# First layer's expert tiles of a vision tower: stationary weights, a first product that comes out turned, and rows split 128 and 64

## The edit

- The first product has the weights as the stationary operand and the turned rows as the moving one, so the hidden layer comes out with hidden units on the partitions: six blocks of 128 units by 128 rows. No turning follows, and no copy of it.
- The 192 features are split into 128 and 64. The weights of the 64 lie for even blocks on partitions 0 to 63 and for odd blocks on 64 to 127. The scattered row carries its last 64 features twice (272 numbers per row in place of 208), so that the turned rows hold them on both halves. GpSimd writes the second copy with a further normalisation of 64 columns per row block.
- GpSimd copies the tile's 128x768 weights to one of two fixed places, and VectorE its 128x384 half-row weights and 128x6 bias.
- The bias goes in with the gelu, which is now six instructions of 128x128 per tile. The second product waits for each of them in turn.
- Turned rows, first product, hidden layer and second product have two PSUM or SBUF places each, and the order on TensorE is: turn rows t+2, first product t+1, second product t.

```diff
--- before.py
+++ after.py
@@ -45,7 +45,10 @@
 CAP1 = NTOK + TS
 NT = (N_IMG * TOK * K0 - E0) // TS + E0
 NT1 = (N_IMG * TOK * K1 - E1) // TS + E1
-ROW0 = D + 2 * E0
+KA = 128
+KH = D - KA
+DX = D + KH
+ROW0 = DX + 2 * E0
 ROW1 = D + 2 * E1
 NX0 = 4
 NY = 4
@@ -228,16 +231,20 @@
         bet_t = sb("bet_t", [128, D])
 
 
-        w1_t = arena1[:, 0:E0 * 2 * F0].rearrange("p (e k f) -> p e k f", e=E0, k=2)
+        w1_t = arena1[:, 0:E0 * F0]
+        w1h_t = arena1[:, E0 * F0:E0 * F0 + E0 * F0 // 2]
+        w_at = E0 * F0 + E0 * F0 // 2
+        w1s = [arena1[:, w_at + n * F0:w_at + (n + 1) * F0] for n in range(2)]
+        w1hs = [arena1[:, w_at + 2 * F0 + n * F0 // 2:w_at + 2 * F0 + (n + 1) * F0 // 2] for n in range(2)]
+        assert w_at + 3 * F0 <= A1_END
+        b1_t = sb("b1_t", [128, E0 * FB0])
         at2_[0] = 0
         w2_t = part([E0, FB0, D])
         xt0 = [part([2, TS]) for _ in range(2)]
         xin0 = [part([ROW0]) for _ in range(NX0)]
         scratch_at = at2_[0]
-        hg = part([F0])
-        hTt = part([FB0, TS])
+        hT0 = [part([FB0, TS]) for _ in range(2)]
         yt0 = [part([D]) for _ in range(4)]
-        yb0 = [part([D]) for _ in range(2)]
         assert at2_[0] <= FREE2
         at2_[0] = scratch_at
         thr0 = part([THR1])
@@ -257,7 +264,9 @@
         rf2_0 = part([NT])
         assert at2_[0] <= scratch_at + 2 * F0
         b2_t = arena0[:, 0:E0 * D]
-        gt0 = slots("gt0", [128, 1])
+        yb0 = [arena0[:, (E0 + n) * D:(E0 + n + 1) * D] for n in range(2)]
+        b1c = slots("b1c", [128, FB0])
+        gt0 = [sb(f"gt0_{n}", [128, 1]) for n in range(4)]
         dst0 = [sb(f"dst0_{n}", [128, 1], u32) for n in range(4)]
         rows_x0 = nc.dram_tensor("rows_x0", (XROWS0, ROW0), fp32).ap()
         rows_y0 = nc.dram_tensor("rows_y0", (NTOK * K0 + 2 * E0 * TS, D), fp32).ap()
@@ -721,12 +732,16 @@
                     g = 2 * r + s
                     op = pool.tensor_scalar(xr0[g % 4][0:R, 0:D], h[0:R, g, :], mv0[0:R, g, 0:1], rs0[0:R, g:g + 1],
                                             ALU.subtract, ALU.mult)
+                for s in range(2):
+                    g = 2 * r + s
+                    op = pool.tensor_scalar(xr0[g % 4][0:R, D:DX], h[0:R, g, KA:D], mv0[0:R, g, 0:1], rs0[0:R, g:g + 1],
+                                            ALU.subtract, ALU.mult)
                 op.then_inc(s_row0, 1)
 
             def dispatch0(r):
                 pool.wait_ge(s_rv0, rv0(r, "wrec"))
                 for s in range(2):
-                    op = pool.tensor_scalar(xr0[(2 * r + s) % 4][0:R, D:D + E0], craw0[0:R, s, :], wrec0[0:R, s:s + 1], None,
+                    op = pool.tensor_scalar(xr0[(2 * r + s) % 4][0:R, DX:DX + E0], craw0[0:R, s, :], wrec0[0:R, s:s + 1], None,
                                             ALU.mult)
                 op.then_inc(s_rp0, 1)
                 pool.wait_ge(s_rv0, rv0(r, "scan"))
@@ -793,7 +808,19 @@
                 if 0 <= r < NP:
                     choose0(r)
 
+            def expert_weights0(t):
+                e = pool.value_load(etab0[0:1, t:t + 1], min_val=0, max_val=E0 - 1)
+                if t >= 2:
+                    pool.wait_ge(s_hp, t - 1)
+                pool.tensor_copy(w1s[t % 2], w1_t[:, bass.ds(e * F0, F0)]).then_inc(s_w1s, 1)
+
+            pool.wait_ge(s_tab0, TAB0)
+            pool.wait_ge(s_w1, 16 * (E0 + 2))
+            expert_weights0(0)
+            expert_weights0(1)
             for t in range(NT):
+                if t + 2 < NT:
+                    expert_weights0(t + 2)
                 pool.wait_ge(s_dst0, t + 1)
                 pool.wait_ge(s_yt0, t + 1)
                 pool.indirect_dma_start(rows_y0, bass.IndirectOffsetOnAxis(dst0[t % 4][:, :], 0),
@@ -1080,15 +1107,18 @@
 
             def gelu(t):
                 act.wait_ge(s_hp, t + 1)
-                if t:
-                    act.wait_ge(s_hTp, t)
-                act.activation(hg[:, :].rearrange("p (b f) -> p b f", b=2), ps[:, 1:3, 0:F0 // 2], ACT.Gelu).then_inc(s_hg, 1)
+                act.wait_ge(s_b1c, t + 1)
+                if t >= 2:
+                    act.wait_ge(s_yp, t - 1)
+                for m in range(FB0):
+                    act.activation(hT0[t % 2][:, m, :], bank[1 + 2 * (t % 2) + m % 2][:, m // 2 * TS:(m // 2 + 1) * TS], ACT.Gelu,
+                                   bias=b1c[t % 2][:, m:m + 1]).then_inc(s_hg, 1)
 
             def gated0(t):
                 act.wait_ge(s_yb0, t + 1)
                 if t >= 4:
                     act.wait_ge(s_ys0[t % 4], 16 * (t // 4))
-                act.activation(yt0[t % 4][:, :], yb0[t % 2][:, :], ACT.Copy, scale=gt0[t % 2][:, :]).then_inc(s_yt0, 1)
+                act.activation(yt0[t % 4][:, :], yb0[t % 2][:, :], ACT.Copy, scale=gt0[t % 4][:, :]).then_inc(s_yt0, 1)
 
             for t in range(NT):
                 gelu(t)
@@ -1515,36 +1545,42 @@
                 dve.wait_ge(s_tTp, t + 1)
                 if t >= 2:
                     dve.wait_ge(s_hp, t - 1)
-                dve.tensor_copy(xt0[t % 2][0:HW, :, :], bank[0][0:HW, 0:2 * TS].rearrange("p (k r) -> p k r", k=2)).then_inc(s_tT, 1)
-
-            def tile_hidden0(t):
-                dve.wait_ge(s_hTp, t + 1)
-                if t:
-                    dve.wait_ge(s_yp, t)
-                dve.tensor_copy(hTt.rearrange("p (b m) r -> p b (m r)", b=2), ps[:, 3:5, 0:3 * TS]).then_inc(s_hT, 1)
-
-            def tile_out0(t):
+                dve.tensor_copy(xt0[t % 2].rearrange("p k r -> p (k r)"), bank[(0, 7)[t % 2]][:, 0:2 * TS]).then_inc(s_tT, 1)
+
+            def tile_expert0(t):
                 e = dve.value_load(etab0[0:1, t:t + 1], min_val=0, max_val=E0 - 1)
+                if t >= 2:
+                    dve.wait_ge(s_hg, FB0 * (t - 1))
+                dve.tensor_copy(b1c[t % 2][:, :], b1_t[:, bass.ds(e * FB0, FB0)]).then_inc(s_b1c, 1)
+                if t >= 2:
+                    dve.wait_ge(s_hp, t - 1)
+                dve.tensor_copy(w1hs[t % 2], w1h_t[:, bass.ds(e * (F0 // 2), F0 // 2)]).then_inc(s_w1hs, 1)
                 dve.wait_ge(s_xi0[t % NX0], 16 * (t // NX0 + 1))
+                if t >= 4:
+                    dve.wait_ge(s_yt0, t - 3)
+                dve.tensor_copy(gt0[t % 4][:, :], xin0[t % NX0][:, bass.ds(e + DX, 1)]).then_inc(s_gt0, 1)
+                if t >= 4:
+                    dve.wait_ge(s_ys0[t % 4], 16 * (t // 4))
+                dve.tensor_copy(dst0[t % 4][:, :], xin0[t % NX0][:, bass.ds(e + (DX + E0), 1)]).then_inc(s_dst0, 1)
+                return e
+
+            def tile_out0(t, e):
                 if t >= 2:
                     dve.wait_ge(s_yt0, t - 1)
-                dve.tensor_copy(gt0[t % 2][:, :], xin0[t % NX0][:, bass.ds(e + D, 1)]).then_inc(s_gt0, 1)
-                if t >= 4:
-                    dve.wait_ge(s_ys0[t % 4], 16 * (t // 4))
-                dve.tensor_copy(dst0[t % 4][:, :], xin0[t % NX0][:, bass.ds(e + (D + E0), 1)]).then_inc(s_dst0, 1)
-                dve.wait_ge(s_gt0, t + 1)
                 dve.wait_ge(s_yp, t + 1)
-                dve.tensor_tensor(yb0[t % 2][:, :], bank[5][:, 0:D], b2_t[:, bass.ds(e * D, D)], ALU.add).then_inc(s_yb0, 1)
-
+                dve.tensor_tensor(yb0[t % 2][:, :], bank[5 + t % 2][:, 0:D], b2_t[:, bass.ds(e * D, D)], ALU.add).then_inc(s_yb0, 1)
+
+            dve.wait_ge(s_w1, 16 * (E0 + 2))
+            experts = {}
             tile_rows0(0)
+            experts[0] = tile_expert0(0)
             tile_rows0(1)
-            tile_hidden0(0)
-            for t in range(1, NT):
-                if t + 1 < NT:
-                    tile_rows0(t + 1)
-                tile_hidden0(t)
-                tile_out0(t - 1)
-            tile_out0(NT - 1)
+            experts[1] = tile_expert0(1)
+            for t in range(NT):
+                if t + 2 < NT:
+                    tile_rows0(t + 2)
+                    experts[t + 2] = tile_expert0(t + 2)
+                tile_out0(t, experts[t])
 
             dve.wait_ge(s_w4, 3 * 16)
 
@@ -2084,38 +2120,36 @@
 
             def rows_in(t):
                 pe.wait_ge(s_xi0[t % NX0], 16 * (t // NX0 + 1))
-                if t:
-                    pe.wait_ge(s_tT, t)
+                if t >= 2:
+                    pe.wait_ge(s_tT, t - 1)
                 for k in range(2):
-                    tr = pe.transpose(bank[0][0:HW, k * TS:(k + 1) * TS], xin0[t % NX0][:, k * HW:(k + 1) * HW], ident[:, :])
+                    tr = pe.transpose(bank[(0, 7)[t % 2]][:, k * TS:(k + 1) * TS], xin0[t % NX0][:, k * KA:(k + 1) * KA], ident[:, :])
                 tr.then_inc(s_tTp, 1)
 
-            def hidden(t, e):
+            def hidden(t):
                 pe.wait_ge(s_tT, t + 1)
-                if t:
-                    pe.wait_ge(s_hg, t)
-                for b in range(2):
-                    for k in range(2):
-                        mm = pe.matmul(bank[1 + b][:, 0:F0 // 2], xt0[t % 2][0:HW + k, k, :],
```

(99 more changed lines are left out.)

## The program it belongs to

```python
def _L0_ffn_ref(x, router_w, router_b, w1, b1, w2, b2, gamma, beta):
    B, N, D, E, K = (4, 1024, 192, 8, 2)
    H = 4 * D
    logits = jnp.einsum('bnd,de->bne', x, router_w) + router_b
    topv, topi = jax.lax.top_k(logits, K)
    w = jax.nn.softmax(topv.astype(jnp.float32), axis=-1).astype(x.dtype)
    onehot = (topi[..., None] == jnp.arange(E)).astype(x.dtype)
    we = jnp.einsum('bnk,bnke->bne', w, onehot)
    out = jnp.zeros_like(x)
    for e in range(E):
        h = jax.nn.gelu(jnp.einsum('bnd,dh->bnh', x, w1[e]) + b1[e], approximate=False)
        y_e = jnp.einsum('bnh,hd->bnd', h, w2[e]) + b2[e]
        out = out + y_e * we[..., e:e + 1]
    y = x + out
    mu = jnp.mean(y, axis=-1, keepdims=True)
    var = jnp.mean((y - mu) ** 2, axis=-1, keepdims=True)
    return (y - mu) * jax.lax.rsqrt(var + LN_EPS) * gamma + beta
...
    h = h + _L0_attn_ref(_layernorm(h, axis=-1), ...)
    h = h + _L0_ffn_ref(_layernorm(h, axis=-1), ...)
```

## Where the time went without the edit

| | |
|---|---|
| time, median of 3 | 1261.67 us (1259.9 to 1267.59) |
| the profiled execution: its own time, its span | 1268.55 us, 1266.6 us |
| busy, share of the span | TensorE 84%, its weight loads 71%, VectorE 47%, GpSimd 39%, ScalarE 31% |
| granted TensorE clock, mean; in the expert loop from 400 to 550 us | 0.879; 1.00 |
| expert loop, 350 to 590 us, x43: gelu of 128x768 | 811 ns |
| the same: gate, 128x192, ScalarE | 455 ns |
| the same: VectorE copy of the turned 128x768 | 957 ns |
| the same: GpSimd scatter | 961 ns |

### One profiled run, no edit

The page is one execution under the profiler, slowest core; times in us unless marked ns, Lnnn a source line. Parts: engine busy times, 40 slices in busy tenths (PEclk is TensorE's granted clock), DMA queues, the critical chain, the costliest instruction groups (busy, mean ns, idle before and its releaser), DMA issues.

```text
span 1266.6 us, 22952 instructions
## 1 busy us (share of the span) xinstructions
PE 1063.6 (84%) x6733; PEld 903.4 (71%) x6733; DVE 591.5 (47%) x2018; ACT 387.8 (31%) x1303; POOL 498.5 (39%) x829
## 2 busy tenths in 40 slices
PE   5899999997399999994789999888986576899940
PEld 2898899886277777773678887777876475788830
DVE  3344545554223333332456666545543124566646
ACT  1122223222022222221255564344452010344420
POOL 0123455454411111111232345565666463366630
PEclk9987889886589999997799998888897697899975
DMA  6221312244401111115000000200020012455546
GB/s 215 68 72 59 105 59 68 70 114 124 108 24 36 40 40 40 40 37 137 23 11 12 12 21 30 89 25 26 26 63 29 22 44 80 123 140 140 140 132 200
DMA packets 49933, 90.05 MB, mean 71 GB/s; under 512 B 12245, under 2 KB 36130, under 8 KB 49399
## 3 DMA queue, kind: packets, MB, share of 16 engines
q1 hardware_dynamic: 35958, 59.82, 16.8%
q0 software_dynamic: 12480, 24.91, 6.1%
q10 hardware_dynamic: 1376, 3.86, 1.0%
HBM read 61.89 MB, written 32.01 MB: 74 GB/s over the span
## 4 chain that ended last, share of the span: by engine, by line
PE 65%; POOL 10%; issue 8%; DVE 7%; DMA 5%; ACT 3%; SPq 2%; DVEq 0%; POOLq 0%; ACTq 0%
PE ps L2099 9%; PE ps L2118 7%; PE ps L1888 6%; PE ps L2155 6%; PE ps L2358 5%; POOL rows_x L910 4%; PE ps L2373 3%; PE ps L1893 2%; DMA arena<-rows_y 2%; PE ps L2110 2%; PE ps L2163 2%; POOL arena L917 2%; ACT arena L1131 2%; PE ps L2173 2%; PE ps L2347 2%
## 5 line engine op out<-in xcount | busy, mean ns | idle before, releaser
L799 POOL DMA_INDIRECT rows_y<-arena,dst x43 | 41.3, 961 | 210.2 <-ACT arena L1091 205.9
L2099 PE MATMUL ps<-arena 96*128 (+1 forms) x344 | 123.1, 501 | 0.0
L956 POOL DMA_INDIRECT rows_y<-arena,dst x87 | 84.3, 969 | 75.7 <-issue 42.6
L910 POOL DMA_INDIRECT rows_x<-arena,pos x88 | 90.5, 1028 | 27.4 <-issue 22.7
L1131 ACT ACTIVATE arena<-arena,nmx 108x108 f32<-108x108 f32 x264 | 97.4, 373 | 9.4 <-DVE nmx L1683 9.4
L2118 PE MATMUL ps<-arena 128*128 x516 | 91.0, 326 | 1.8 <-DVE arena L1537 1.8
L2099 PEld LDWEIGHTS ps<-arena 96*128 96x128 f32 (+1 forms) x344 | 64.1, 197 | 36.6 <-issue 3.6
L1524 DVE COPY arena<-ps 128x768 f32<-128x768 f32 x43 | 41.2, 957 | 100.5 <-PE ps L2110 100.5
L2118 PEld LDWEIGHTS ps<-arena 128*128 128x128 f32 x516 | 82.8, 190 | 2.3 <-issue 2.1
L1888 PE MATMUL ps<-arena 126*108 126x193 f32 x352 | 79.4, 384 | 3.2 <-issue 1.8
L917 POOL TENSOR_TENSOR arena<-arena,rden 108x432 f32<-108x432 f32 x66 | 58.0, 906 | 50.1 <-DVE rden L1697 50.1
(11 more groups left out here) (292 smaller groups left out, 2321.1 us busy)
## 6 DMA issues: line engine op xcount, KB each, us to landing
arena<-rows_x SPq DMA_DIRECT2D x87, 112.0 KB, 2.0
arena<-in_x SPq DMA_DIRECT2D x22, 425.2 KB
arena<-in_w SPq DMA_DIRECT2D x16, 576.0 KB, 5.7
arena<-rows_x SPq DMA_DIRECT2D x43, 104.0 KB, 1.9
arena<-in_tok_w SPq DMA_DIRECT2D x1, 3780.0 KB
rows_x<-in_pad_c SPq DMA_DIRECT2D x32, 112.0 KB
arena<-rows_y SPq DMA_DIRECT2D x11, 324.0 KB
yl<-rows_y SPq DMA_DIRECT2D x21, 162.0 KB
```

What stands on the lines that cost most here:

```text
L910: pool.indirect_dma_start(rows_x1, bass.IndirectOffsetOnAxis(pos1[j % 4][0:n, s, k:k + 1], 0), xr[g % 8][0:n, :], None).then_inc(s_scat1[j ...
L956: pool.indirect_dma_start(rows_y1, bass.IndirectOffsetOnAxis(dst1[t % NO][:, :], 0), yt1[t % NO][:, :], None).then_inc(s_ys[t % NO], 16)
L2099: mm = pe.matmul(bank[1 + b][:, 0:F0 // 2], xt0[t % 2][0:HW + k, k, :], w1_t[0:HW + k, :, :, :].rearrange("p e k f -> p (e k f)") [:, bass ...
```

## On the chip

Faster: a run takes 2.8% less time than it did.

The changed kernel took 1229.54 us (median of 4, 1223.15 to 1237.19); the kernel before, with its runs beside it, 1262.53 us. The ratio is 0.9717, 95% interval 0.967 to 0.9764, so 33 us less. The forecast was 1218 us, a gain of 44 us: the time is within the range, and a quarter of the gain is missing.

What follows compares the result with a forecast made beforehand. The prediction took TensorE to bound the expert loop, its period falling from 5.42 to 4.30 us over 43 tiles. Its terms summed as 1261.7 - 48 (loop) + 4 (routing stage) = 1218 us, range 1204 to 1237.

Steps and rivals of the forecast that it cites:

- TensorE has less work per tile: Expert loop: TensorE is the bound, and its period per tile falls from 5.42 to 4.30 us, 48 us over 43 tiles.
- The transposes of the hidden layer: Expert loop, TensorE: the six transposes leave the chain of waits, 0.66 us less per tile.
- The term that was mis-sized: Expert loop, TensorE: period summed as 0.21 + 2.13 + 1.95 us, second product unchanged, no cost for switching to 64 rows.
- the rate of 64-row products: First product, last 64 features: 0.069 us per instruction at 128 columns, modelled on second layer's scores; 0.82 us for twelve.
- The first product's 128-row part: First product on TensorE: six products at the pace of the transposes, 0.11 us per instruction, 1.31 us for twelve.
- GpSimd's copy: Expert loop, off the chain: the 128x768 weight copy stays under 2.4 us and fits with the 1.05 us scatter in 4.3.
- The strongest way to no gain: Expert loop: GpSimd's copy takes 4.1 us, GpSimd bounds at 5.4 us per tile, time about 1265 us; no separate chance given.
- ScalarE's six gelus: Expert loop, off the chain: six small gelus fit in the period; the one large gelu took 0.81 us.
- The routing stage ahead of the loop: Routing stage, on the chain: normalisation paid once at the end and partly in 11 pairs, 4 us with longer rows.
- The second normalisation: Routing stage, GpSimd, on the chain: 64 more columns per row block, about 0.35 us each, 0.7 us per pair.
- 43 periods of 1.12 us less: Expert loop: each tile's period falls from 5.42 to 4.30 us, together 48 us over 43 tiles.

## Review

### Why the prediction was right, and where its gain was too large

**The main cause, as predicted: TensorE has less work per tile.** The time fell by 33 us because a tile of the expert loop takes TensorE 4.57 us in place of 5.42. In the traces the chain of waits is TensorE alone in this loop, before the change and after it. The transposes of the hidden layer (0.66 us) are gone, and the first product takes 1.34 + 0.87 = 2.21 us in place of 2.59. Over 43 tiles that is 36 us, and the whole loop is 41.3 us shorter (242.8 to 201.5); the stages around it give some of this back. Where a changed kernel had more TensorE work in this loop, the time rose with it: with the 64-row products on the whole array, which takes back their pairing and the change to 64 rows, the period was 4.85 us and the time 1245.28 us. No run put the transposes back alone; their share is read from the chain.

**The term that was mis-sized: the price of going to 64 rows and back.** The forecast carried the second product over at 1.95 us and took the period as 0.21 + 2.13 + 1.95 = 4.30 (by its own terms 4.29). Measured were 0.22 + 2.21 + 2.15 = 4.58. Each time TensorE goes from 128-row to 64-row products and back, four gaps of 0.1 us open, two on the way in and two on the way out; the last two fall into the second product. Three measurements show it: with the same products on 128 rows the second product took 1.95 us again; with all 64-row products on one half of the array, nothing paired, it stayed at 2.15; and with a second way in and out per tile the period rose by 0.40 us, to 4.97. The six waits on single gelus do not cost it: one wait in their place left it at 2.15. The Trainium skill, "TensorEngine Tiling (Array Packing)", section "Key Properties", says that changing the tiling mode, and not just the tile, drains TensorE. By that rule every tile pays for two changes of mode; the trace agrees that both cost time, 0.2 us each.

**Where the rate of 64-row products was read from.** The forecast took 0.058 us per instruction from the second layer's scores in the kernel before, 24 instructions of 108 columns in 1.39 us, and so 0.82 us for the twelve of a tile. They took 0.87, but by another sum, and that the two come so near is luck. The scores' 1.39 us are 1.14 us from the first start to the last, and 0.255 us that the last instruction is recorded with. The instruction before them started 0.70 us earlier, as TensorE had to wait, and of the gaps on the way in only one of 0.05 us shows (0.15 us from the first pair to the second). The later pairs start every 0.095 us, which is 0.112 us if scaled to 128 columns. In the expert loop a pair does start every 0.112 us, as a single instruction on 128 rows does: six pairs are 0.67 us, and two gaps of 0.1 make 0.87. The gaps of the way out stood in that trace too, in the products behind the scores, which start 0.185, 0.286 and then 0.183 us after each other where the scores' pairs were 0.095 apart. So the pairing is worth 1.34 - 0.87 = 0.47 us per tile in its own products, and 4.85 - 4.57 = 0.28 us once the second product's 0.20 is taken off. Over 43 tiles that is 12 us.

**The first product's 128-row part** was forecast at 1.31 us from the speed of a transpose, 0.11 us, and took 1.34, 0.112 us per instruction.

**GpSimd's copy.** The strongest way to no gain was that GpSimd copies the tile's 128x768 weights at the rate of its normalisation, 5.3 ns per column and 4.1 us per tile, and becomes the bound. The copy took 837 ns, 1.1 ns per column, and the scatter 982 ns: 1.8 us of a 4.57 us period, and GpSimd waited for others throughout the loop. ScalarE's six gelus took 375 ns each and are not in the chain either; in the steady loop the last had ended 2.8 us before the second product that reads them began.

**The routing stage ahead of the loop: 4 us forecast, 4.9 us in the trace, mostly for another reason.** From the normalised rows of the last pair but one of row blocks to the start of the loop 42.0 us passed before the change and 46.98 after it. The second normalisation took 584 ns per 64 columns by its mean, where 0.35 us were estimated; the last pair's, 1.12 us, lengthens this way. In the earlier pairs it costs nothing that shows: in the run with the 64-row products on the whole array, whose granted clock was as in the kernel before (0.83 from 60 to 120 us in both), the rows of the last pair but one came at 301.0 us against 300.9 before the change. What the prediction didn't see is a collision, and that its 4 us came near 4.9 is luck. The longer work on GpSimd put a scatter beside the loads of the second layer's weights (312.0 and 312.4 us); it landed only after 12 us, and the last pair's rows, which go into the same buffer, waited 3.3 us for it. With those loads moved behind the expert loop that wait was gone, and the way from the last pair but one to the loop's start took 43.66 us in place of 46.98; with the shorter rows and no second normalisation it took 41.8, as before the change (42.0). This is shown by the traces alone: neither kernel's time differs measurably from the changed kernel's (ratios to the kernel before 0.9715 and 0.9736, against 0.9717, each with an interval of half a per cent to either side).

**The sum.** The forecast took 43 periods of 1.12 us less, 48 us. The loop gives 41.3: the missing 0.28 us per period are 12 us, and some 5 us came back that the forecast didn't have, 4.1 of them ahead of the first second product (14.4 us before, 10.3 after), where a tile takes longer than the steady period and the granted clock was 0.5 at first. The routing stage takes 4.9 and the way to the second layer 1.1. The sum is 35 us, and 33 us were measured between the medians. The rest of the difference between the two traces (2 us of later start, 3 us less in the second layer) is within what single executions differ by.

### What to carry to other kernels

Weights as the stationary operand (the one that is loaded into the array) pay where the turned result is what the next product wants: the transposes and their copies go, and here the first product did not get dearer on the bounding engine (2.59 us before, 2.21 after, and 0.20 that it adds to the second). Pairing 64-row products on the array pays only over enough of them in a row, since each way in and out cost 0.4 us here; twelve instructions per tile gained 0.47 us, after two of the gaps, and gave back 0.20 for the other two. A product's price has to be read from the starts of its instructions, together with the first ones of what follows it. Work added to an engine off the chain has to be checked against the transfers that it now meets.

### What the runs showed of the hardware that was not expected

- A change between 128-row and 64-row float32 products of this loop opens two gaps of 0.1 us, in either direction, paired or not. The second gap comes one matmul instruction later than the first (0.205 and 0.214 us on the way in where 0.112 is usual, 0.202 and then 0.267 on the way out where 0.162 is usual).
- The next weights are recorded as loaded about one matmul ahead within either kind, and not across the change: there the load and the matmul start together (453.047 and 453.049 us).
- Six semaphore waits between products, on gelus that had ended 2.8 us before, cost nothing: 2.15 us with six and with one.
- GpSimd copies 128x768 float32 numbers inside SBUF in 837 ns, while its normalisation with two scalars per row takes 1022 ns for 108x192.
- A scatter issued at 312.0 us, with a load of 768 KB issued 0.04 us behind it and the second layer's from 312.4, took 12 us to land. Beside the load of 768 KB alone it took 5.2 us, and the four scatters of the next pair, in the changed kernel, 2.7 to 2.9 us. In the kernel before four scatters issued from 285.3 to 289.3 us, while the first weights were loaded, took 4.9 to 7.4 us, and nothing waited for them.
